# Layer-1 steps moved next to their tiles, one DRAM copy of the pair products, and gathers issued without a scratch write between them

**Trace summary.** How to read it: one execution, slowest core, us unless ns; L and a number is a source line. 1 busy time by engine, 2 the same in 40 slices (tenths; PEclk the granted TensorE clock), 3 DMA queues, 4 the chain that set the end, 5 groups by cost and what they waited for, 6 DMA issues and landing times.

```text
span 558.2 us, 9671 instructions
## 1 busy us (share of the span) xinstructions
PE 435.0 (78%) x3840; PEld 407.6 (73%) x3840; DVE 259.7 (47%) x630; ACT 209.4 (38%) x326; POOL 312.4 (56%) x517
## 2 busy tenths in 40 slices
PE   0076765644449679996689999996999999999896
PEld 0076765522228679994479999983999999999896
DVE  3133433200003368781124788761455978655650
ACT  3023231100002355560123576640345766534532
POOL 6878888878777877777777877787100000000000
PEclk9997877755557799996579999995799999999999
DMA  8233334111114754663139758661685565496422
GB/s 246 70 97 100 97 102 131 25 21 25 24 21 145 249 159 135 172 180 126 22 112 274 261 149 253 175 205 22 220 256 161 165 204 152 166 318 231 132 75 73
DMA packets 32607, 80.24 MB, mean 144 GB/s; under 512 B 6803, under 2 KB 13107, under 8 KB 32051
## 3 DMA queue, kind: packets, MB, share of 16 engines
q1 hardware_dynamic: 24370, 71.22, 40.5%
q0 software_dynamic: 8192, 8.40, 7.3%
HBM read 69.22 MB, written 10.39 MB: 143 GB/s over the span
## 4 chain that ended last, share of the span: by engine, by line
PE 69%; issue 15%; POOL 14%; DMA 1%; ACT 1%; DVE 1%; another core or an unknown queue 0%; ACTq 0%; DVEq 0%; POOLq 0%
PE h1p L467 13%; PE h1p L468 13%; PE h1p L469 12%; PE misc L499 12%; POOL emb L287 11%; PE misc L467 6%; PE misc L468 6%; PE misc L469 5%; POOL gap L293 3%; PE misc L482 2%; DMA emb<-tables_dram,idx 0%; DMA xi<-x_dram 0%; DVE dg L413 0%; ACT whi L310 0%
## 5 line engine op out<-in xcount | busy, mean ns | idle before, releaser
L287 POOL DMA_INDIRECT emb<-tables_dram,idx x256 | 254.6, 995 | 77.1 <-POOL gap L293 43.1
L396 DVE TENSOR_TENSOR wlo<-wraw,whi 128x256 fp32r<-128x256 f32 (+1 forms) x448 | 158.7, 419 | 65.1 <-ACT whi L310 51.3
L467 PE MATMUL h1p<-xhi,whi 128*128 128x256 f32 x512 | 155.2, 303 | 4.1 <-ACT h1f L339 3.5
L469 PE MATMUL h1p<-xhi,wlo 128*128 128x256 f32 x512 | 152.8, 298 | 0.6 <-issue 0.3
L468 PE MATMUL h1p<-xlo,whi 128*128 128x256 f32 x512 | 153.0, 299 | 0.3
L310 ACT CAST whi<-wraw 128x1024 fp32r<-128x1024 f32 (+1 forms) x112 | 117.2, 1049 | 70.4 <-PE h1p L469 45.1
L467 PEld LDWEIGHTS h1p<-xhi,whi 128*128 128x128 f32 x512 | 106.7, 208 | 5.2 <-issue 4.7
L499 PE MATMUL misc<-z 64*64 64x64 f32 x1024 | 67.6, 270 | 54.6 <-issue 53.4
L469 PEld LDWEIGHTS h1p<-xhi,wlo 128*128 128x128 f32 x512 | 105.9, 207 | 2.2 <-issue 1.9
L468 PEld LDWEIGHTS h1p<-xlo,whi 128*128 128x128 f32 x512 | 106.3, 208 | 0.9 <-issue 0.5
L499 PEld LDWEIGHTS misc<-z 64*64 64x64 f32 x1024 | 46.1, 162 | 76.0 <-issue 73.6
(11 more groups left out here) (34 smaller groups left out, 528.3 us busy)
## 6 DMA issues: line engine op xcount, KB each, us to landing
wraw<-w_dram SPq DMA_DIRECT2D x96, 512.0 KB
wraw<-w_dram SPq DMA_DIRECT2D x16, 500.0 KB
emb<-tables_dram,idx POOLq DMA_INDIRECT x256
gram_scratch<-dg SPq DMA_DIRECT2D x4, 1024.0 KB
out_dram<-res SPq DMA_DIRECT2D x16, 250.0 KB
gram_scratch<-dg SPq DMA_DIRECT2D x4, 512.0 KB
gc<-gram_scratch SPq DMA_DIRECT2D x16, 128.0 KB
xi<-x_dram SPq DMA_DIRECT2D x1, 128.0 KB, 2.0
```

Source lines behind the costliest of these rows:

```text
L287: nc.gpsimd.indirect_dma_start(emb[:, n % 2, k, t, f * D:(f + 1) * D], None, tables, bass.IndirectOffsetOnAxis(ap=idx[:, BT * n + t, 2 * k ...
L396: last = nc.vector.tensor_tensor(wlo[:, u % RING, part], wraw[:, u % RAWS, part], whi[:, u % RING, part].bitcast(fp32), ALU.subtract)
L467: nc.tensor.matmul(dst, whi[:, slot, cols], hi, start=start, stop=False, skip_group_check=True)
L469: return nc.tensor.matmul(dst, wlo[:, slot, cols], hi, start=False, stop=stop, skip_group_check=True)
```

**Starting point.**

| what | value |
|---|---|
| median of 3 runs | 559.83 us (558.65 to 560.26) |
| the profiled execution's own time | 560.02 us |
| span in the profile | 558.2 us |
| TensorE matmul busy | 435.0 us (78%), 3,840 instructions |
| VectorE busy | 259.7 us (47%) |
| ScalarE busy | 209.4 us (38%) |
| GpSimd busy | 312.4 us (56%), 517 instructions |
| HBM read and written | 69.22 MB and 10.39 MB |

**Task.**

```python
e = emb_tables[jnp.arange(F)[None, :], x]          # B=1024, F=32 tables, D=64
gram = jnp.einsum('bid,bjd->bij', e, e)
iu, ju = jnp.triu_indices(F, k=1)
cross = gram[:, iu, ju]                            # 496 pair products per row
h = jnp.concatenate([e.reshape(B, F * D), cross], axis=1)
h = jax.nn.relu(h @ W1 + b1)                       # 2544 -> 1024
h = jax.nn.relu(h @ W2 + b2)                       # -> 512
logits = h @ W3 + b3                               # -> 1000
return jax.nn.sigmoid(logits)
```

**Modification.** Three things are changed together. The scratch write after each gather, and the wait for it, are gone. The products are written to DRAM once, 1 MB per block, where a second write of half of them made each row longer; the rows that wrap around are now read at a shifted place, so `pair_rows` puts W1's rows in another order, 31 per group of 32, and the unused partitions are zeroed once. The schedule puts the "emb" steps of a block directly behind the transposes that feed them, spreads layers 2 and 3 of the block before over all tiles, and changes which steps stand between "gram", "move", "pairs" and "pair". PE's waits on the product copies are counted from the list.

```diff
...
@@ -43,52 +42,45 @@
         yield ("l3", n, k)
         yield ("out", n, k)
 
+    def steps_with_previous(n):
+
+        yield ("tr", n, 1)
+        yield from emb(n, 0, 2)
+        yield from l2(n - 1, 0)
+        for m in range(2, KP):
+            yield ("tr", n, m)
+            yield from (l2(n - 1, m - 1) if m <= 4 else l3(n - 1, m - 5) if m < 7 else emb(n, 11, 12))
+            yield from emb(n, 2 * m - 2, 2 * m if m < KP - 2 else 2 * m - 1) if m < 7 else ()
+
     yield ("tr", 0, 0)
-    yield ("tr", 0, 1)
     for n in range(BLOCKS):
         if n == 0:
-            for m in range(2, KP - 1):
-                yield from emb(n, 2 * m - 4, 2 * m - 2)
+            for m in range(1, KP - 2):
+                yield from emb(n, 2 * m - 2, 2 * m)
                 yield ("tr", n, m)
+            yield ("tr", n, 6)
             yield from emb(n, 10, 11)
-            yield ("tr", n, KP - 1)
+            yield ("tr", n, 7)
             yield from emb(n, 11, 12)
         else:
-            for k in range(4):
-                yield from emb(n, k, k + 1)
-                yield ("tr", n, k + 2)
-                yield from l2(n - 1, k)
-            yield from emb(n, 4, 5)
-            yield ("tr", n, 6)
-            yield from emb(n, 5, 6)
-            yield ("tr", n, 7)
-            yield from l3(n - 1, 0)
-            yield from l3(n - 1, 1)
-            yield from emb(n, 6, 8)
+            yield from steps_with_previous(n)
         yield ("gram", n)
-        if n == 0:
-            yield from emb(n, 12, 13)
-        else:
-            yield from emb(n, 8, 11)
+        yield from emb(n, 12, 14)
         yield ("move", n)
         if n > 0:
             yield from l3(n - 1, 2)
-            yield from emb(n, 11, 14)
-        else:
-            yield from emb(n, 13, 14)
+        yield from emb(n, 14, 15)
         yield ("pairs", n)
-        yield from emb(n, 14, 16)
+        yield from emb(n, 15, 16)
         yield ("pair", n, 0)
-        if n + 1 < BLOCKS:
-            yield ("tr", n + 1, 0)
         yield ("pair", n, 1)
         yield ("pair", n, 2)
-        if n + 1 < BLOCKS:
-            yield ("tr", n + 1, 1)
         yield ("pair", n, 3)
         yield ("h1", n)
         if n > 0:
             yield from l3(n - 1, 3)
+        if n + 1 < BLOCKS:
+            yield ("tr", n + 1, 0)
     for k in range(4):
         yield from l2(BLOCKS - 1, k)
     for k in range(4):
@@ -110,10 +102,13 @@
 
         return STEP[item] + 1
 
+    def grams_before(*item):
+        return sum(o[0] == "gram" for o in ITEMS[:ITEMS.index(item)])
+
     def outs_before(item):
         return sum(ITEMS.index(o) < ITEMS.index(item) for o in OUTS)
 
-    gd = nc.dram_tensor("gram_scratch", [4 * F, GROW, QB], fp32, kind="Internal").ap()
+    gd = nc.dram_tensor("gram_scratch", [4 * F, F, QB], fp32, kind="Internal").ap()
 
     ctx = ExitStack()
     with ctx:
...
@@ -250,16 +244,17 @@
                         sp.wait_ge(s_gc, 64 * n)
                     sp.wait_ge(s_dga, GROUPS * (n + 1))
                     sp.wait_ge(s_dgv, GROUPS * (n + 1))
-                    sp.dma_start(gd[:, 0:F, :], dg[:]).then_inc(s_gdw, 16)
-                    sp.dma_start(gd[:, F:GROW, :], dg[:, 0:F // 2, :]).then_inc(s_gdw, 16)
+                    sp.dma_start(gd, dg[:]).then_inc(s_gdw, 16)
                 if kind == "move":
-                    sp.wait_ge(s_gdw, 32 * (n + 1))
+                    sp.wait_ge(s_gdw, 16 * (n + 1))
                     if n > 0:
                         sp.wait_ge(s_gclo, n)
+                    else:
+                        sp.wait_ge(s_gczero, 1)
                     for kk in range(4):
                         src = bass.AP(tensor=gd.tensor, offset=(CROSS * kk + 1) * QB,
-                                      ap=[[(GROW + 1) * QB, F], [F * GROW * QB, 4], [1, CROSS * QB]])
-                        sp.dma_start(gc[F * kk:F * (kk + 1), :, :, :].rearrange("i c s q -> i c (s q)"),
+                                      ap=[[(F + 1) * QB, F - 1], [F * F * QB, 4], [1, CROSS * QB]])
+                        sp.dma_start(gc[F * kk:F * (kk + 1) - 1, :, :, :].rearrange("i c s q -> i c (s q)"),
                                      src).then_inc(s_gc, 16)
                 if kind == "out":
                     j = k[0]
@@ -274,7 +269,6 @@
         def _(pool):
             nc.gpsimd.iota(offs[:], [[0, BLOCKS * BT], [V, F]], base=0, channel_multiplier=0).then_inc(s_offs, 1)
             pool.wait_ge(s_idx, 1)
-            gaps = 0
             for n in range(BLOCKS):
                 if n == 1:
                     pool.wait_ge(s_idx, 2)
@@ -289,10 +283,6 @@
                                     bass.IndirectOffsetOnAxis(
                                         ap=idx[:, BT * n + t, 2 * k + f:2 * k + f + 1], axis=0),
                                 ).then_inc(s_emb[n % 2][m], 16)
-                                gaps += 1
-                                nc.gpsimd.iota(gap[:], [[1, 96]], base=0,
-                                               channel_multiplier=0).then_inc(s_gap, 1)
-                                pool.wait_ge(s_gap, gaps)
 
 
         @block.scalar
@@ -367,7 +357,7 @@
                     transposed_hi(n, k[0])
                 if kind == "gram":
                     if n > 0:
-                        act.wait_ge(s_gdw, 32 * n)
+                        act.wait_ge(s_gdw, 16 * n)
                     gram_copies(n)
                 if kind == "pairs":
                     pairs_hi(n)
@@ -385,6 +375,7 @@
             dve.wait_ge(s_offs, 1)
             nc.vector.tensor_tensor(idx[:, 0:BT, :], xi[:, 0:BT, :], offs[:, 0:BT, :], ALU.add).then_inc(s_idx, 1)
             nc.vector.tensor_tensor(idx[:, BT:, :], xi[:, BT:, :], offs[:, BT:, :], ALU.add).then_inc(s_idx, 1)
+            nc.vector.memset(gc[:], 0.0).then_inc(s_gczero, 1)
 
             def weight_lo(u):
                 if u >= len(STEPS):
@@ -449,7 +440,7 @@
                     transposed_lo(n, k[0])
                 if kind == "gram":
                     if n > 0:
-                        dve.wait_ge(s_gdw, 32 * n)
+                        dve.wait_ge(s_gdw, 16 * n)
                     gram_copies(n)
                 if kind == "pairs":
                     pairs_lo(n)
@@ -520,9 +511,8 @@
                 if k == 0:
                     if n > 0:
                         pe.wait_ge(s_sig, 4 * n)
-                    grams = GROUPS * (n + 1)
-                    pe.wait_ge(s_dga, grams)
-                    pe.wait_ge(s_dgv, grams)
+                    pe.wait_ge(s_dga, GROUPS * grams_before("l2", n, k))
+                    pe.wait_ge(s_dgv, GROUPS * grams_before("l2", n, k))
                 for c in range(4):
                     if bank == 0 and c % 2 == 0:
                         pe.wait_ge(s_h1lo, 4 * n + 2 * half + c // 2 + 1)
@@ -538,9 +528,8 @@
                     pe.wait_ge(s_h2lo, 2 * n + 1)
                 if k >= 2:
                     pe.wait_ge(s_sig, 4 * n + k - 1)
-                    if n + 1 < BLOCKS:
-                        pe.wait_ge(s_dga, GROUPS * (n + 2))
-                        pe.wait_ge(s_dgv, GROUPS * (n + 2))
+                    pe.wait_ge(s_dga, GROUPS * grams_before("l3", n, k))
+                    pe.wait_ge(s_dgv, GROUPS * grams_before("l3", n, k))
                 for c in range(H2 // P):
                     if (k, c) == (0, 2):
                         pe.wait_ge(s_h2lo, 2 * n + 2)
@@ -575,8 +564,9 @@
     for t in range(CROSS):
         for kk in range(4):
             shift = CROSS * kk + t + 1
-            for i in range(F if shift < F // 2 else F // 2):
-                a, b = sorted(2 * (j % KT) + j // KT for j in (i, (i + shift) % F))
+            for i in range(F - 1):
+                at = (i, i + shift) if i + shift < F else (i + shift - F, i + 1)
+                a, b = sorted(2 * (j % KT) + j // KT for j in at)
                 rows[t, F * kk + i] = F * D + a * F - a * (a + 1) // 2 + b - a - 1
     return rows
 
```

More of the change, by code:

```diff
@@ L15 @@
 CROSS = 4
-GROW = F + F // 2
 OT = 125
@@ L136, in recsys_kernel @@
         warm = sb("warm", [OT, 1], fp32)
-        gap = sb("gap", [P, 96], i32)
         emb = sb("emb", [P, 2, KT, BT, 2 * D], fp32)
@@ L164, in recsys_kernel @@
         s_idx = sem("s_idx")
-        s_gap = sem("s_gap")
         s_emb = [[sem(f"s_emb{i}_{m}") for m in range(KP)] for i in range(2)]
@@ L179, in recsys_kernel @@
         s_gc = sem("s_gc")
+        s_gczero = sem("s_gczero")
         s_gchi = sem("s_gchi")
```

**After the run.** Slower: a run takes 33.4% more time than it did.

The changed kernel takes 747.44 us (median of 10 runs, 744.21 to 750.15), the kernel before 559.9 us in the same comparison. The ratio is 1.334, with a 95% interval of 1.330 to 1.337. The range forecast was 498 to 556 us.

A forecast was written before the change was run, and what follows sets the result against it. TensorE was taken to set the time once block 0's tiles had landed, the gathers until then. Sum: 560 - 20 (head) - 15 (block 2's products) - 5 (block 0's products) = 520 us, range 498 to 556.

The forecast's parts named there:

- Gathers would follow each other in 1.05 to 1.2 us, and TensorE's wait at the head would shrink by 16 to 26 us: Head, block 0's 64 gathers: without scratch write each starts 0.25 to 0.4 us sooner; 16 to 26 us saved.
- all of it counts because TensorE idles there: Head of the chain: the whole 16 to 26 us saved on block 0's gathers shortens the kernel.
- The slow products and their bursts in step with the gathers: Products of blocks 0 to 2: 65, 31, 21 us in bursts while gathers ran; block 3's, after them, 5.5 us.
- The gain of 5 us for denser gathers: Block 0's products: denser gathers could slow them or, with one burst per gather, save some 10 us; 5 us taken.
- Gathers over near 295 us and 15 us saved on block 2: All 256 gathers end near 295 us, not 393, before block 2's products near 340 us; about 15 us saved.
- The way of the pair rows through DRAM roughly cancels: Products through DRAM: dropped half write shortens the way, fewer steps cover it in blocks 1 to 3; roughly cancels.
- were to keep their 84 to 89 us: The blocks between, at 84 to 89 us each, should keep their time.
- The strongest way to the other side: Back-to-back gathers hold up products and layer 1 until near 220 us; block 0 50 us later; 575 us or more; slower 0.15.

**Why the prediction was wrong.**

The changed kernel took 747.4 us against 559.9 us, and the forecast was 520 us. The main cause is the missing pause between gathers. With the scratch write and its wait taken out of the old kernel, and nothing else changed, it took 661.5 us, beside 564.3 us for the old one; with them put back into the new one, it took 651.9 us instead of 747.4 us. So the pause accounts for about 96 to 101 of the 187 us. It is the time that it takes which counts, and not the wait: in the old kernel a shorter write that was still waited for, with gathers every 1.38 us in place of 1.45 us, took 659.1 us, and a longer one that was not waited for, with gathers every 1.70 us, took 541.1 us. The second cause is that the products are read back by DMAs of 31 rows: with the pause in place, reads of 32 rows instead of 31 took the new kernel from 651.9 to 572.7 us, 76 to 79 us. What is left, 1.8% [0.8%, 2.8%] or about 10 us, belongs to the rest together (the single write, the order of the steps, the zeroed rows); it was not taken apart.

- **Gathers would follow each other in 1.05 to 1.2 us, and TensorE's wait at the head would shrink by 16 to 26 us.** They follow in 1.25 us, so the first term was a little too large (64 times 0.20 us is 13 us, and the 64th gather ended at 83.7 us, where it had ended at 97.3 us). The step that failed is that all of it counts because TensorE idles there. In the old kernel TensorE was at work for 47.0 of the 69.4 us from 28 to 97.4 us, beside the gathers. At 1.25 us it could hardly work: it got one instruction every 1.40 us, and for 90 us none at all, while ScalarE, which makes its next operands, stood still for 77 us as well. Block 0's products started at 252 us instead of 103.5 us. In place of a gain of 20 us stands a loss near 100 us; part of the late start comes back, since the products then run mostly while GpSimd has stopped or is done (with the pause alone taken out of the old kernel, those of block 0 took 20.5 us where they took 65 us, and those of blocks 1 to 3 took 18 us where they took 57 us).
- **The slow products and their bursts in step with the gathers.** The trace of before already showed TensorE stopped by "issue", in bursts one gather apart, and fast with no gathers about. Here are three of its bursts:

```profile
138.83 0.51 PE L499 MATMUL misc<-z 64*64 64x64 f32 x4 [0.95 <-issue]
140.29 0.50 PE L499 MATMUL misc<-z 64*64 64x64 f32 x5 [0.95 <-issue]
141.75 0.48 PE L499 MATMUL misc<-z 64*64 64x64 f32 x4 [0.96 <-issue]
```

The forecast took this as a cost of gathers being present and so wanted them over sooner. The runs show that it is a cost of too little time between them: in the old kernel with gathers every 1.70 us, block 0's products took 11.7 us, where they took 65 us at 1.45 us. The gain of 5 us for denser gathers rested on one burst per gather; in the changed kernel a burst had shrunk to one or two matmuls, with 32 of the 256 products done from 252.3 to 274.7 us. The other 224 took 6 us, after GpSimd had stopped at 270.7 us:

```profile
274.00 0.26 PE L490 MATMUL misc<-z 64*64 64x64 f32 x1 [1.14 <-issue]
274.70 5.93 PE L490 MATMUL misc<-z 64*64 64x64 f32 x224 [0.44 <-issue]
```

- **Gathers over near 295 us and 15 us saved on block 2.** They ended at 422 us, because GpSimd had to wait, for 22 us from 183.5 us and for 57 us from 270.7 us, for buffers that the starved TensorE had not read. The products of block 2, at 543 to 549 us and in 5.5 us, did run without gathers, but long after the loss.
- **The way of the pair rows through DRAM roughly cancels.** This was read off the byte count and the number of steps. The number of rows was passed over. A read set took 23.8 us where it took 4.8 us, at 25 GB/s, and TensorE waited 78.0 us in all for the pair rows. This term was put at about 0 and measured 76 to 79 us. The stretches between the products of one block and the next, which were to keep their 84 to 89 us, took 112 to 135 us, with these waits among them.
- **The strongest way to the other side.** It named the right mechanism (gathers back to back hold up the products and layer 1, until the first 192 are through). But it put that end near 220 us and the delay at 50 us. The 192nd gather ended at 270.7 us, after a stop of 22 us for a buffer, and block 0's products ended 112 us later than before (280.6 instead of 168.3 us). It put no price on the reads, and "575 us or more" starts below what its own terms give, 595 us (560 + 50 - 15). It also got too small a chance, 15%, for a mechanism whose signs were in the rows.

What stays open is by which path the gathers stop the other engines. The starved engines show "issue" and "remote" in front of their instructions, which says that they waited for nothing the profile can name. Nor is the spacing the whole of it: from 134 to 141 us TensorE ran 34 matmuls without a break, with gathers still every 1.25 us, and no run explains this burst. The DMA queue that brings instructions is not seen to be slow: one packet of 16 KB took 0.7% of the DMA engines' time from 132 to 140 us in the changed kernel, and one took 0.8% in the same 8 us of the kernel before. Whether the engines are slow to ask for such packets can't be read from a trace of this kind. The gathers' data is no heavy load either: 2.10 MB in 80 us, 13.6% of the DMA engines, from 40 to 120 us. The Trainium skill's page "SBUF — State Buffer", in the section on who interferes with whom, has the rule that a DMA never contends with a compute engine, and gives DMA ports of its own there. By that rule the arrival of the gathered rows in SBUF would not be what holds the others up. TensorE, ScalarE and VectorE stood still here beside gathers issued by GpSimd, for 89.9, 77.3 and 77.1 us at a stretch; no run shows whether any of that happened at SBUF.

**What to carry to other kernels.**

Where GpSimd issues many small indirect DMAs and other engines have empty stretches marked "issue" in step with them, try more time between the gathers before trying less; here 1.70 us was 18 us better than 1.45 us (one run), and 1.38 us or less cost 93 us or more. More time has its own price, since it makes the gathers' total longer: at 1.70 us they had become the limit. Idle time on an engine off the critical path is not always waste. Count the partitions of every DMA when its shape changes: one row fewer, 31 for 32, took a read set from between 5.5 and 7.4 us to between 24.5 and 26.1 us.

**What the runs showed of the hardware.**

- There is a steep edge in the spacing of gathers: every 1.45 us the kernel took 558.8 us, every 1.38 us 659.1 us, with the same list of instructions on GpSimd and only a shorter write among them. Between 1.25 and 1.38 us the time hardly changes (657.6 to 661.5 us).
- With gathers every 1.25 us TensorE got one instruction every 1.40 us (in the changed kernel and in the old one without the pause); the beat is not that of the gathers. When GpSimd paused at 183.5 us in the changed kernel, that beat went on until 188.6 us and ScalarE was back at 197.8 us.
- TensorE's clock was granted at half, 1.2 GHz, throughout the starved stretch (a granted clock of 0.50 from 40 to 140 us), while TensorE hardly ran. It was back at 2.4 GHz (1.00, from 500 to 520 us) in stages in which TensorE was busy without a break.
- Four reads of 124 KB and 31 rows ran at a flat 25 GB/s; four of 128 KB and 32 rows were issued and landed in 5.5 to 7.4 us beside other traffic.
